# Row statistics of h1 in two halves, transposes of h1 by row tile, and new instruction orders in a four-layer graph network kernel

## The diff under test

For h1 (`H1`, index 2) the statistics signals count two parts, and bn_stats, variance, power and offset run for row tiles 0 and 1 and then for 2 and 3. The products of the second convolution (`f_m2`, `f_y`), of the last hop (`f_x2`) and the transposes `k_xn` become pieces of one bank or row tile, that the orders can place one by one. `f_hT` transposes both column halves of one row tile at a time. `f_q` computes tiles 0 and 1 by column half: the first call the products of half 0 for both, the second those of half 1. All orders of all five engines are new lists; the loop body of TensorE is shown around the change.

```diff
+        PARTS = (1, 1, 2, 1, 1)
+        rows_of = lambda k, s: slice(s * NT // PARTS[k], (s + 1) * NT // PARTS[k])
...
             def normed(g, dst, src, k, i, func=ACT.Relu, **more):
-                act.wait_ge(off_made[k].sem, off_made[k].after(g, 1))
+                act.wait_ge(off_made[k].sem, off_made[k].after(g, i * PARTS[k] // NT + 1))
...
                 ins = dve.bn_stats(bns[k][:, i], (x_in, rows, xf, xa, xb)[k][:, i])
-                if i == NT - 1:
+                if (i + 1) % (NT // PARTS[k]) == 0:
                     ins.then_inc(bn_made[k].sem, 1)
...
-            def variance(g, k):
-                chain, b, t = c_stats[k], bns[k], tmp[k]
-                dve.wait_ge(bn_made[k].sem, bn_made[k].after(g, 1))
+            def variance(g, k, s=0):
+                chain, v = c_stats[k][s], rows_of(k, s)
+                b, t, add = bns[k][:, v], tmp[k][:, :, v], sums[k][:, v]
+                dve.wait_ge(bn_made[k].sem, bn_made[k].after(g, s + 1))
...
-            def f_y(g, half):
+            def f_y(g, half, k):
                 pe.wait_ge(m2_lo.sem, m2_lo.after(g, half + 1))
-                for k in range(2):
-                    ps = bank(g, Y, k) if half == 0 else bank_of(Y, k)
+                ps = bank(g, Y, k) if half == 0 else bank_of(Y, k)
...
-            def f_hT(g, c):
-                ps = bank(g, HT, c)
-                for i in range(NT):
-                    if c == 0:
-                        pe.wait_ge(h_made[H1].sem, h_made[H1].after(g, i + 1))
-                    ins = pe.transpose(ps[:, i * P:(i + 1) * P], h1[:, i, c * P:(c + 1) * P], ident[:])
-                ins.then_inc(ht_full.sem, 1)
+            def f_hT(g, i):
+                banks = [bank(g, HT, c) if i == 0 else bank_of(HT, c) for c in range(DT)]
+                pe.wait_ge(h_made[H1].sem, h_made[H1].after(g, i + 1))
+                for c in range(DT):
+                    ins = pe.transpose(banks[c][:, i * P:(i + 1) * P], h1[:, i, c * P:(c + 1) * P], ident[:])
+                    if i == NT - 1:
+                        ins.then_inc(ht_full.sem, 1)
...
             def f_q(g, i):
-                pe.wait_ge(h1_lo.sem, h1_lo.after(g, 2))
+                if i < 2:
+                    pe.wait_ge(h1_lo.sem, h1_lo.after(g, i + 1))
+                    for n in range(2):
+                        hh, hl = h1t(n)[i]
+                        ps = bank(g, Q, n) if i == 0 else bank_of(Q, n)
+                        ins = products(ps[:, 0:D + 2], three(hh, hl, wq[:, 0, i], wq[:, 1, i]), i == 0, i == 1)
+                        if i == 1:
+                            ins.then_inc(q_full.sem, 1)
+                    return
...
# TensorE, loop body, from the products of m2 to the product with v
-                    (0, f_m2, 0), (0, f_m2, 1), (2, k_outT, 0), (2, k_attend, 7), (0, f_y, 0), (2, k_outT, 1),
-                    (0, f_y, 1), (1, k_xp, 0), (1, k_xp, 1), (1, k_xc, 0), (1, k_xc, 1), (0, f_hT, 0), (0, f_hT, 1),
-                    (1, k_xn, 0), (1, k_xn, 1), (0, f_sj), (0, f_q, 0), (0, f_q, 1), (2, k_ax, 0, 0), (0, f_q, 2),
+                    (0, f_m2, 0, 0), (0, f_m2, 0, 1), (0, f_m2, 1, 0), (0, f_m2, 1, 1), (2, k_outT, 0),
+                    (2, k_attend, 7), (0, f_y, 0, 0), (2, k_outT, 1), (0, f_y, 1, 0), (0, f_y, 0, 1), (0, f_y, 1, 1),
+                    (1, k_xp, 0), (1, k_xp, 1), (0, f_hT, 0), (1, k_xc, 0), (1, k_xc, 1), (0, f_hT, 1), (0, f_hT, 2),
+                    (0, f_hT, 3), (1, k_xn, 0), (1, k_xn, 1), (1, k_xn, 2), (1, k_xn, 3), (0, f_sj), (0, f_q, 0),
...
# VectorE, loop body, around the statistics of h1
-                    (1, f_y, 0), (1, f_y, 1), (1, bn, 2, 0), (1, bn, 2, 1), (1, bn, 2, 2), (1, bn, 2, 3),
-                    (1, variance, 2), (3, bn, 4, 0), (0, variance, 0), (1, offset, 2), (3, bn, 4, 1), (3, bn, 4, 2),
+                    (2, k_hT), (3, k_outT, 1), (1, f_y, 0), (1, bn, 2, 0), (1, bn, 2, 1), (1, variance, 2, 0),
+                    (1, f_y, 1), (1, bn, 2, 2), (1, bn, 2, 3), (1, offset, 2, 0), (1, variance, 2, 1), (3, bn, 4, 0),
+                    (3, bn, 4, 1), (3, bn, 4, 2), (1, offset, 2, 1), (0, bn, 0, 2), (0, bn, 0, 3), (3, bn, 4, 3),
...
```

More of the change, by code:

```diff
@@ L244, in graph_layers @@
         dn_read = Signal(sem("dn_read"), 1)
-        var_made = [Signal(sem(f"var_made{k}"), 1) for k in range(5)]
-        off_made = [Signal(sem(f"off_made{k}"), 1) for k in range(5)]
+        var_made = [Signal(sem(f"var_made{k}"), PARTS[k]) for k in range(5)]
+        off_made = [Signal(sem(f"off_made{k}"), PARTS[k]) for k in range(5)]
         h0_hi = Signal(sem("h0_hi"), 1)
@@ L270, in graph_layers @@
         ax_lo = Signal(sem("ax_lo"), 2)
-        bn_made = [Signal(sem(f"bn_made{k}"), 1) for k in range(5)]
-        c_stats = [Chain(sem(f"c_stats{k}"), 2) for k in range(5)]
+        bn_made = [Signal(sem(f"bn_made{k}"), PARTS[k]) for k in range(5)]
+        c_stats = [[Chain(sem(f"c_stats{k}_{s}"), 2) for s in range(PARTS[k])] for k in range(5)]
         c_be = Chain(sem("c_be"), 1)
@@ L302, in graph_layers @@
         kept = Signal(sem("kept"), 1)
-        rstd_made = [Signal(sem(f"rstd_made{k}"), 1) for k in range(5)]
+        rstd_made = [Signal(sem(f"rstd_made{k}"), PARTS[k]) for k in range(5)]
         h0_lo = Signal(sem("h0_lo"), NT)
@@ L517, in set_up_weights, with p_rstd @@
                     pool.tensor_tensor(w[:, 1], src, w[:, 0].bitcast(F32), ALU.subtract).then_inc(set_pool, 1)
-            def p_rstd(g, k):
-                if k == H1 and not seen(g, 1):
+            def p_rstd(g, k, s=0):
+                if k == H1 and s == 0 and not seen(g, 1):
                     set_up_weights()
-                pool.wait_ge(var_made[k].sem, var_made[k].after(g, 1))
-                pool.tensor_tensor(rstd[k][:], var[k][:], mhalf[:], ALU.pow).then_inc(rstd_made[k].sem, 1)
+                v = rows_of(k, s)
+                pool.wait_ge(var_made[k].sem, var_made[k].after(g, s + 1))
+                pool.tensor_tensor(rstd[k][:, v], var[k][:, v], mhalf[:, v], ALU.pow).then_inc(rstd_made[k].sem, 1)
             def f_h0(g, i):
@@ L1302, in turn @@
+                    (0, f_dn2), (1, bn, 3, 2), (2, k_unit, 5, 0), (0, f_conv1, 0), (0, f_conv1, 1),
+                    (2, k_unit, 5, 1), (0, f_conv1, 2), (0, f_conv1, 3), (0, bn, 1, 0), (0, bn, 1, 1), (0, bn, 1, 2),
+                    (0, f_zT, 0), (0, f_zT, 1), (1, bn, 3, 3), (0, f_zT, 2), (1, variance, 3), (0, bn, 1, 3),
+                    (2, k_unit, 6, 0), (0, f_zT, 3), (1, offset, 3),
                 ))
@@ new lines, in _ @@
+                (0, offset, 2, 0), (0, offset, 2, 1), (1, bn, 0, 2), (1, bn, 0, 3), (0, f_hT, 0), (0, f_hT, 1),
+                (0, f_q, 0), (0, f_q, 1), (0, f_max, 0), (0, f_mask, 0), (0, f_q, 2), (0, f_max, 1), (0, f_q, 3),
+                (0, f_mask, 1), (0, f_max, 2), (0, f_max, 3), (0, f_mask, 2), (0, f_mask, 3), (0, f_al, 0),
+                (0, f_al, 1), (0, f_al, 2), (0, f_al, 3), (1, variance, 0), (0, f_sum, 0), (1, offset, 0),
+                (0, f_r, 0), (0, f_sum, 1), (1, f_H, 0), (0, f_sum, 2), (0, f_r, 1), (1, f_H, 1), (0, f_sum, 3),
@@ new lines, in _ @@
+                (1, f_H, 2), (1, f_H, 3), (1, f_h0), (0, f_r, 2), (0, f_r, 3), (1, f_HT, 0), (1, f_HT, 1),
+                (0, f_x2, 0), (0, f_x2, 1), (1, f_HT, 2), (1, f_HT, 3), (1, f_be), (1, f_dn, 0), (1, f_m, 0),
+                (1, f_dn, 1), (1, f_m, 1), (0, bn, 3, 0), (1, f_dn, 2), (1, f_dn, 3), (1, f_u, 0), (1, f_u, 1),
+                (0, bn, 3, 1), (0, bn, 3, 2), (1, f_dn2), (1, f_conv1, 0), (0, bn, 3, 3), (0, variance, 3),
+                (1, f_conv1, 1), (1, f_conv1, 2), (1, f_conv1, 3), (1, bn, 1, 0), (1, bn, 1, 1), (0, offset, 3),
@@ new lines, in _ @@
+                (1, f_zT, 0), (1, f_zT, 1), (1, f_zT, 2), (1, bn, 1, 2), (1, bn, 1, 3), (1, variance, 1),
+                (1, f_zT, 3), (1, f_xw, 0), (1, f_xw, 1), (0, k_hT), (1, f_m2, 0), (1, f_m2, 1), (2, bn, 0, 0),
+                (2, bn, 0, 1), (1, f_y, 0), (1, bn, 2, 0), (1, f_y, 1), (1, bn, 2, 1), (1, bn, 2, 2),
+                (1, variance, 2, 0), (1, bn, 2, 3), (1, variance, 2, 1), (1, offset, 2, 0), (2, bn, 0, 2),
+                (2, bn, 0, 3), (1, offset, 2, 1), (0, k_split, 0), (2, variance, 0), (1, f_hT, 0), (1, f_hT, 1),
@@ new lines, in _ @@
+                (0, k_xc), (1, f_q, 0), (2, offset, 0), (1, f_q, 1), (1, f_max, 0), (1, f_mask, 0), (1, f_q, 2),
+                (1, f_max, 1), (1, f_q, 3), (1, f_mask, 1), (1, f_max, 2), (1, f_max, 3), (1, f_mask, 2),
+                (1, f_mask, 3), (0, k_split, 1), (1, f_al, 0), (1, f_al, 1), (1, f_al, 2), (1, f_al, 3),
+                (0, k_unit, 0, 0), (0, k_unit, 0, 1), (2, f_H, 0), (2, f_H, 1), (0, k_unit, 1, 0), (0, k_unit, 1, 1),
+                (1, f_sum, 0), (1, f_sum, 1), (0, k_unit, 2, 0), (0, k_unit, 2, 1), (1, f_sum, 2), (1, f_r, 0),
@@ new lines, in _ @@
+                (1, bn, 3, 1), (2, f_conv1, 3), (2, bn, 1, 0), (2, bn, 1, 1), (1, bn, 3, 2), (1, bn, 3, 3),
```

(127 more changed lines are left out.)

600 lines of the change are left out of this document (277 added, 323 removed).

## The computation

```python
h = relu(layernorm(x));  x = x + L0(h, adj)      # hypergraph convolution, twice
h = relu(layernorm(x));  x = x + L1(h, adj)      # masked attention-like diffusion, three hops
h = relu(layernorm(x));  x = x + L2(h, adj)      # 8 heads, tanh(A * scores)
h = relu(layernorm(x));  x = x + L3(h, adj)      # relu((a @ x) @ K) * mask

# L0, second convolution, where the change begins
m = Be[:, :, None] * einsum('nce,nch->neh', H, xw)
y = Dn[:, :, None] * einsum('nce,neh->nch', H, m) + b2 ;  x1 = x + y + h0
# L1, where the change ends
h1 = relu(layernorm(x1))
Xw = h1 @ Wv + bv ;  sj = Xw @ aw[:d] ;  si = Xw @ aw[d:]
out = relu(sum_k(T^k h1 @ Wk[k] + bk[k])),  T = row-normalised A * exp(leaky_relu(sj + si + ab))
```

## Where the time went without the edit

| what | value |
| --- | --- |
| median of 3 runs | 1493.6 us (1492.59 to 1493.71) |
| the profiled execution's own time | 1493.04 us |
| its span in the profile | 1491.3 us |
| TensorE matmul busy | 1420.7 us (95%), 9806 instructions |
| VectorE busy | 1270.5 us (85%), 2883 instructions |
| ScalarE busy | 934.9 us (63%), 1645 instructions |
| GpSimd busy | 341.5 us (23%), 408 instructions |

### Its profile

How to read it: one execution, slowest core, us unless ns; L and a number is a source line. 1 busy time by engine, 2 the same in 40 slices (tenths; PEclk the granted TensorE clock), 3 DMA queues, 4 the chain that set the end, 5 groups by cost and what they waited for, 6 DMA issues and landing times.

```text
span 1491.3 us, 27483 instructions
## 1 busy us (share of the span) xinstructions
PE 1420.7 (95%) x9806; PEld 1061.0 (71%) x9806; DVE 1270.5 (85%) x2883; ACT 934.9 (63%) x1645; POOL 341.5 (23%) x408
## 2 busy tenths in 40 slices
PE   7788999999999999999999999999999999999887
PEld 6777777767777777777777677776777777677544
DVE  6687989989798998979889897988989899896854
ACT  2445576674756766575676756667575666756554
POOL 2421032212132121223222222221221322212110
PEclk9999999999999999999999999999999999999999
DMA  7111212211213132021312212131221213302020
GB/s 231 43 57 51 76 53 93 93 57 34 89 58 120 57 97 79 28 91 56 120 56 73 84 47 91 56 120 56 70 70 50 105 56 106 113 1 83 4 85 15
DMA packets 67017, 108.97 MB, mean 73 GB/s; under 512 B 4560, under 2 KB 23568, under 8 KB 66960
## 3 DMA queue, kind: packets, MB, share of 16 engines
q1 hardware_dynamic: 66960, 108.22, 22.0%
HBM read 99.82 MB, written 8.39 MB: 73 GB/s over the span
## 4 chain that ended last, share of the span: by engine, by line
PE 40%; issue 27%; DVE 19%; ACT 6%; POOL 5%; DMA 1%; POOLq 0%; DVEq 0%; ACTq 0%; SPq 0%
PE ring_f L1429 19%; PE ring_b L1429 8%; DVE att L1254 4%; PE ring_b L1707 3%; PE pv_acc L1723 3%; POOL xf L536 2%; DVE tr_l L1033 2%; DVE inc_t L1059 2%; ACT hf L613 2%; PE ring_f L1625 2%; PE ring_f L1627 2%; PE ring_f L1626 2%; POOL rstd L523 1%; DVE own_s L1212 1%; POOL xf L543 1%
## 5 line engine op out<-in xcount | busy, mean ns | idle before, releaser
L1254 DVE TENSOR_TENSOR att<-ring_b,at 128x1024 f32<-128x1024 f32 x256 | 306.3, 1215 | 17.5 <-PE ring_b L1707 16.6
L773 ACT ACTIVATE att<-att 128x1024 f32<-128x1024 f32 x256 | 264.5, 1054 | 80.6 <-DVE att L1254 78.8
L523 POOL TENSOR_TENSOR rstd<-var,mhalf 128x4 f32<-128x4 f32 x80 | 80.8, 1014 | 501.9 <-DVE var L1024 501.8
L1429 PE MATMUL ring_f<-w,uz 128*128 128x256 f32 (+1 forms) x896 | 188.1, 334 | 1.3 <-DVE uz L1033 0.6
L1429 PEld LDWEIGHTS ring_f<-w,uz 128*128 128x128 f32 x896 | 150.1, 190 | 33.7 <-issue 12.7
L1723 PE MATMUL pv_acc<-att,xp_n 128*32 128x512 f32 x1024 | 136.8, 606 | 3.5 <-ACT att L773 2.0
L1707 PE MATMUL ring_b<-xc_t,xp_s 32*128 32x512 f32 x1536 | 128.6, 425 | 7.9 <-DVE att L1254 7.3
L1429 PEld LDWEIGHTS ring_f<-m,inc_n 128*128 128x128 f32 x1024 | 124.4, 190 | 16.5 <-DVE own_s L1212 9.2
L1429 PE MATMUL ring_f<-m,inc_n 128*128 128x256 f32 x1024 | 130.8, 285 | 3.9 <-DVE m L1038 1.5
L1707 PEld LDWEIGHTS ring_b<-xc_t,xp_s 32*128 32x128 f32 x1536 | 66.0, 183 | 81.8 <-issue 47.1
L549 POOL TENSOR_TENSOR h<-h,xb 128x256 f32<-128x256 f32 x60 | 64.3, 1100 | 247.8 <-ACT h L800 247.7
(11 more groups left out here) (189 smaller groups left out, 3282.1 us busy)
## 6 DMA issues: line engine op xcount, KB each, us to landing
at<-in_adjT SPq DMA_DIRECT2D x32, 1024.0 KB, 6.0
rows<-in_adjT SPq DMA_DIRECT2D x16, 1024.0 KB, 5.5
adj_n<-in_adj SPq DMA_DIRECT2D x16, 1024.0 KB, 5.4
adj_n<-in_adjT SPq DMA_DIRECT2D x16, 1024.0 KB, 5.5
x_in<-in_x SPq DMA_DIRECT2D x16, 512.0 KB, 3.9
out_x<-h SPq DMA_DIRECT2D x15, 512.0 KB, 6.6
wrow<-in_adj SPq DMA_DIRECT2D x16, 256.0 KB, 6.1
att<-in_Wk SPq DMA_DIRECT2D x3, 256.0 KB, 4.4
```

What stands on the lines that cost most here:

```text
L523: pool.tensor_tensor(rstd[k][:], var[k][:], mhalf[:], ALU.pow).then_inc(rstd_made[k].sem, 1)
L773: act.activation(v, v, ACT.Tanh).then_inc(tanh_made.sem, 1)
L1254: dve.tensor_tensor(att[:, u % 2, 2 * half:2 * half + 2], ring_b[half][:], at[:, u % NT].unsqueeze(1).broadcast_to([P, 2, N]), ALU.mult).t ...
L1429: ins = pe.matmul(dst, lhsT, rhs, start=(first and n == 0), stop=(last and n == len(pairs) - 1), skip_group_check=True)
```

## Forecast, written ahead of the run

TensorE was taken to set the end, with only its idle time to win. From 1493.6 us, 9 us less waiting for h1 and 1 us for added operations gave about 1485 us, range 1475 to 1496.

## Measured

Run time went down by 0.83%.

The changed kernel takes 1479.62 us (median of four runs, 1478.97 to 1483.41) against 1493.09 us for the kernel before in the same comparison (1491.16 to 1493.71): 13.5 us less, a ratio of 0.9917 with a 95% interval of 0.9897 to 0.9937. The span of the profiled execution went from 1491.3 to 1477.2 us.

What follows compares the result with a forecast made beforehand.

Steps and rivals of the forecast that it cites:

- two terms of its sum: The 9 us taken off for the shorter wait for h1 and the 1 us added for extra VectorE and GpSimd operations.
- the idle time of TensorE ahead of the transposes of h1: TensorE's wait for h1 before transposing it, over all 16 graphs: expected to fall from 12.2 to about 3 us.
- the last row tiles about 1 us sooner: End of the h1 chain: only half of 1.81 us evictions and 1.39 us bn_stats remain behind y's last product.
- the statistics' extra steps on VectorE to hide: Five small VectorE operations, an offset and a power of about 1 us per graph: hidden, about 1 us loss overall.
- the wait ahead of the product with v: TensorE's idle time after the h1 transposes: 7.5 us stays, because the copy starts a little later relative to its transposes.
- no change of order can bring more than idle time: TensorE, busy 891.53 of 909.00 us in the steady stretch, sets the end; reordering gains at most its idle time.
- The gain term of 9 us: Ahead of the h1 transposes: TensorE idle time falling from 12.2 to about 3 us, entered as minus 9 us.
- The loss term of 1 us: Overall cost of the split's added VectorE operations, offset and power, otherwise taken as hidden: plus 1 us.
- the way to the other side: Added statistics, 0.9 us per graph, delay attention's multiplications and evictions; half reaches the end: 7 us, about 1500 us; slower 0.17.
- head and tail keep their idle time: First and last stretches of the run, outside the steady part: their idle time was expected to stay unchanged.

## Afterwards

### Why the prediction came near, and what in it failed

The prediction was 1485 us (its terms, 1493.6 - 9 + 1, add up to 1485.6) with a range of 1475 to 1496; 1479.6 us was measured. The direction and the rough size held, but two terms of its sum were far off: the gain was three times the one taken, and the loss fourteen times. They partly cancelled, so that the number came this near is in part luck.

*Main cause.* The statistics of the first two row tiles no longer wait for the last two, so ScalarE starts on the first rows of h1 2.0 us earlier (2.60 instead of 4.60 us behind the start of the product that follows y). The fixed orders let about half of this through to the product with v, which starts 7.5 instead of 8.56 us behind that product in each graph of the loop. Both are needed. With the statistics in halves alone, in the old orders, that stretch stayed at 8.61 us and the kernel took 1490.6 us, against 1493.3 us for the kernel before. With the halves and two list steps (on VectorE two offsets of other layers behind the low parts of the transposed h1, on ScalarE a copy ahead of a normed row) the stretch took 7.83 us and the kernel 1483.8 us; with those two steps alone 8.56 and 1492.3 us. With the statistics put back into one part and the new orders kept, 9.0 and 1508.5 us, though that includes a stop of 1.86 us per turn in orders laid for early rows. The new orders add a smaller gain of their own (a wait of 0.45 us in eight of ten turns that is gone with and without the halves), and one step of VectorE that comes late in them gave about half of the whole gain back: moved to its old place, it brings 13.8 us.

*Right: where the wait for h1 lies.* The prediction named the idle time of TensorE ahead of the transposes of h1 and expected it to fall from 12.2 to about 3 us; it fell to 4.0 us. It expected the last row tiles about 1 us sooner; in one steady graph ScalarE's last row ends 1.2 us sooner, at 5.43 instead of 6.67 us behind the start of the product that follows y. It expected the statistics' extra steps on VectorE to hide, and no loss from them is seen: with all of them kept and one other step moved, the kernel takes 1465.8 us.

*Right in the reason, short in size: the wait ahead of the product with v.* It was expected to stay at 7.5 us; it rose to 10.3 us, for the reason given, as both column halves are complete only at the end. Transposed by column half again, the wait is 4.7 us and the kernel takes 1477.9 us, no slower.

*Failed: that no change of order can bring more than idle time.* The gain term of 9 us was mis-sized. It was counted from the idle time of the matmul row alone, and a part of TensorE's waiting stands in that row as busy time. In one graph before, the eight transposes took 0.73, 0.33 and 0.76 us in three pieces with 0.81 us of waits, 2.63 us in all; after, 0.41 and 0.82 us in two pieces with one wait of 0.38 us, 1.61 us in all. Of the 1.02 us won there, 0.43 us are idle time and 0.59 us are counted as busy; the row of the weight loads shows a wait of 0.29 us for a row of h1 inside the first of the three pieces. The Trainium skill, "Perfetto Trace Analysis", section "Identifying the Most-Contended Engine", says that the matmul busy share is not a good measure of how close a kernel is to roofline, and names the busy share of weight loads among those to use instead. The trace agrees: for the same work the weight loads' busy time went from 1061.0 to 1057.3 us only, while the matmuls' fell by 14.5 us.

In the changed kernel idle time as a whole looks untouched (70.6 and 71.0 us), but only because VectorE's late step in the new loop body, the second split of the heads' input, added 12.4 us ahead of the heads' scores. With that split moved back, the span is 27.3 us shorter than before: 15.1 us less busy time and 12.2 us less idle time. By the medians the change is then worth 27.5 us (1493.3 to 1465.8), three times the 9 us that were taken. An estimate from the stretch up to the product with v, 1.06 us in each of sixteen graphs, puts about 17 us of it to h1.

*Failed: the loss term of 1 us.* The prediction read VectorE's new list around the statistics, and not the rest of it. In the loop body the second split of the heads' input, 1.22 us, had come to stand in front of the first gating of the attention scores. TensorE waited 1.23 us at the second scores in each of ten loop turns. Moved back, this one step brings 13.8 us (1479.6 to 1465.8). The loss was of the kind named as the way to the other side (work of VectorE in front of attention's multiplications), but its source was a reordered old step and not the added statistics.

*Failed in part: that head and tail keep their idle time.* Where each graph's product with v starts shows what was won: 6.7 us up to the fifth graph, 2.9 us over the ten turns of the loop, and 4.5 us from the fifteenth graph to the end. So 11.2 of the 14.1 us of the span came outside the loop, where the late split stands in one turn only. Of the first 6.7 us, 1.6 us were won before the first product with v and go with the granted clock of the profiled execution there (0.95 before and 1.00 after, from 40 to 70 us); the two turns up to the fifth graph win 1.8 us each.

What stays open: a loop turn without the late split is 86.4 us, with the halves and two list steps in the old orders 87.6 us. Of these 1.2 us per turn, about 0.4 us are the wait ahead of the first convolution's second product (0.45 us in eight of ten turns), which the new orders remove even with the statistics in one part, and about 0.4 us lie in the stretch up to the product with v (7.83 against 7.46 us), where that mixed kernel still waits 0.44 and 0.16 us ahead of the later transposes. The rest, about 0.4 us, was not taken apart. Nor did any run lay a full set of orders for statistics in one part, so what such orders could bring by themselves is not shown.

### What to carry to other kernels

Where every engine runs one fixed list, a shorter chain is worth only what the lists behind it let through: follow the earlier result through each engine's next step, and look for an instruction of another stage that waits in front of it. When a whole order is laid anew, compare each long step of the loop body with its place in the written-out lists; a step of 1.2 us in front of a release cost its own length again in each of ten turns here. Price an interrupted run of matmuls by the whole stretch, from its first wait to its end, and not by the idle time alone. And when a sum of idle time doesn't move, look at its groups: here 12.4 us more at one place hid 12.0 us less at the others.

### What was not expected of the hardware

GpSimd's power took 0.70 to 0.71 us for two elements per partition and 1.0 us for four, so two halves cost 0.4 us more than the whole, and not another 1 us. A run of six transposes took 0.82 us while a single one between two waits shows 0.33 us, and two that show as one busy piece of 0.73 us have a wait of 0.29 us in the row of their weight loads: a wait inside a run is not all counted as idle.
